# Rows of a selective scan made one chunk ahead, and the sums of its states moved one chunk later

**Profile.** The page is one execution under the profiler, slowest core; times in us unless marked ns, Lnnn a source line. Parts: engine busy times, 40 slices in busy tenths (PEclk is TensorE's granted clock), DMA queues, the critical chain, the costliest instruction groups (busy, mean ns, idle before and its releaser), DMA issues.

```text
span 5527.8 us, 67520 instructions
## 1 busy us (share of the span) xinstructions
PE 3909.1 (71%) x23040; PEld 2568.6 (46%) x23040; DVE 3446.0 (62%) x6145; ACT 2103.3 (38%) x3731; POOL 625.7 (11%) x484
## 2 busy tenths in 40 slices
PE   3577768676677776768676786766777767686766
PEld 2344536354363544536444363543535445364433
DVE  2357576665757657576565756657576575765657
ACT  1243344433335343343433444333353433434343
POOL 0001102011020100102011010110201011020111
PEclk8777788887788887888777887877888888887778
DMA  2110101001010011100001010110100101000100
GB/s 79 26 24 24 28 24 21 8 24 28 24 28 16 12 26 24 28 24 13 17 24 28 24 25 4 24 28 24 28 17 10 26 24 28 24 14 14 24 2 2
DMA packets 65088, 123.29 MB, mean 22 GB/s; under 512 B 9498, under 2 KB 58802, under 8 KB 59954
## 3 DMA queue, kind: packets, MB, share of 16 engines
q1 hardware_dynamic: 64692, 118.27, 8.9%
HBM read 87.83 MB, written 30.41 MB: 21 GB/s over the span
## 4 chain that ended last, share of the span: by engine, by line
issue 37%; PE 36%; DVE 14%; ACT 7%; POOL 3%; DMA 2%; SPq 1%; DVEq 0%; ACTq 0%; POOLq 0%
PE ps_bb L741 5%; DVE sb_hst L1091 4%; PE ps_am L560 4%; PE ps_sc L510 3%; PE ps_bc L717 2%; PE ps_sc L508 2%; PE ps_bc L718 2%; PE ps_bc L719 2%; DMA sb_ks<-part_scratch 2%; PE ps_sc L535 2%; ACT sb_tmp L1373 1%; PE ps_am L562 1%; POOL sb_parts L1611 1%; PE ps_sc L533 1%; PE ps_bc L695 1%
## 5 line engine op out<-in xcount | busy, mean ns | idle before, releaser
L932 DVE TENSOR_REDUCE sb_mx<-ps_sc 128x4 f32<-128x1024 f32 (+1 forms) x384 | 462.9, 1221 | 626.3 <-PE ps_sc L510 621.9
L508 PE MATMUL ps_sc<-sb_mask_qk,sb_identb 128*128 128x128 bf16 x2048 | 469.8, 282 | 520.7 <-DMA sb_ks<-part_scratch 428.1
L695 PE MATMUL ps_bc<-sb_hst,sb_ident 128*128 128x512 f32 x1024 | 620.8, 738 | 257.2 <-DVE sb_hst L1100 256.1
L1091 DVE TENSOR_TENSOR_SCAN sb_hst<-sb_da,sb_dbu 128x1024 f32<-128x1024 f32 x256 | 598.8, 2339 | 0.0
L1373 ACT ACTIVATE sb_tmp<-ps_sc 128x768 f32<-128x768 f32 x512 | 410.7, 810 | 364.4 <-PE ps_sc L541 359.2
L508 PEld LDWEIGHTS ps_sc<-sb_mask_qk,sb_identb 128*128 128x128 bf16 x2048 | 267.8, 133 | 605.5 <-DMA sb_ks<-part_scratch 346.2
L510 PE MATMUL ps_sc<-sb_ks,sb_qs 72*128 72x256 bf16 (+1 forms) x2048 | 490.0, 327 | 0.0
L1621 POOL TENSOR_TENSOR sb_nb_acc<-sb_nb_acc,sb_brow 128x512 f32<-128x512 f32 x256 | 335.3, 1310 | 1218.2 <-ACT sb_brow L1508 1218.2
L695 PEld LDWEIGHTS ps_bc<-sb_hst,sb_ident 128*128 128x128 f32 x1024 | 213.3, 225 | 495.6 <-DVE sb_hst L1100 330.0
L1117 DVE TENSOR_TENSOR sb_dbu<-sb_brow,sb_u 128x1024 f32<-128x1024 f32 x256 | 314.1, 1232 | 205.7 <-ACT sb_brow L1464 203.9
L671 PE MATMUL ps_bb<-sb_bcp,sb_pick 96*128 96x512 bf16 x512 | 228.8, 447 | 233.1 <-ACT sb_x_yn L1464 135.1
(11 more groups left out here) (206 smaller groups left out, 7544.6 us busy)
## 6 DMA issues: line engine op xcount, KB each, us to landing
sb_qs<-part_scratch SPq DMA_DIRECT2D x96, 384.0 KB
sb_ks<-part_scratch SPq DMA_DIRECT2D x96, 384.0 KB
part_scratch<-sb_parts SPq DMA_DIRECT2D x192, 128.0 KB, 2.3
sb_xin<-in_x SPq DMA_DIRECT2D x16, 256.0 KB, 27.2
out_y<-sb_nb_acc SPq DMA_DIRECT2D x16, 256.0 KB, 2.4
sb_da<-in_w SPq DMA_DIRECT2D x1, 1024.0 KB
sb_dbu<-in_gate_up SPq DMA_DIRECT2D x1, 1024.0 KB
sb_hst<-in_gate_up SPq DMA_DIRECT2D x1, 1024.0 KB
```

What stands on the lines that cost most here:

```text
L508: mm(dst[:, (j + 1) * n - P:(j + 1) * n], identb[:, :], mask_qk[:, :], start=True, stop=False, skip_group_check=True)
L695: last = mm(bc.buf("y")[:, d * T:(d + 1) * T], ident[:, :], hsr.buf(use)[:, j * T:(j + 1) * T], start=False, stop=(g == NCH - 1 and j == 1))
L932: V.tensor_reduce(mx[:, 2 * s + qt, h0:h0 + 2 * T // n], sc.buf(use).rearrange("p (h k) -> p h k", k=n), AX.X, ALU.max, negate=True).then_ ...
L1091: V.tensor_tensor_scan(hsr.buf(use), dar.buf(use), dbr.buf(use), 0.0, ALU.mult, ALU.add)\
```

**Timings so far.**

| | before |
|---|---|
| time, median of 3 runs | 5528.89 us (5528.84 to 5535.56) |
| profiled execution: time, span | 5529.57 us, 5527.8 us |
| mean granted TensorE clock | 0.803 of full speed |
| PE busy | 3909.1 us (71%) |
| DVE (VectorE) busy | 3446.0 us (62%) |
| ACT busy | 2103.3 us (38%) |
| POOL busy | 625.7 us (11%) |
| chain that ended last | issue 37%, PE 36%, DVE 14%, ACT 7% |

**Reference program.**

```python
dBu = dt[..., None] * Bm[:, :, None, :] * u[..., None]
def step(h, e):
    da, dbu, c = e
    h = da * h + dbu
    y = jnp.einsum('bdn,bn->bd', h, c)
    return (h, y)
...
y = jnp.moveaxis(ys, 0, 1) + u * D
```

**Patch.**

- The rows of B for `g` 1 are spread and copied ahead of the loop, between the attention steps there. In the loop, a chunk with `d` 0 now handles the C rows of `g + 1`, and a chunk with `d` 1 the B rows of `g + 2`; before, they were the B rows and the C rows of `g + 1`.
- PE sums the states of chunk `c - 1` in chunk `c`, behind its two attention steps and its rows. Before, it summed chunk `c` at the end of chunk `c`.
- The order of uses of `ps_bb` follows.

```diff
-ROWS = 4
+ROWS_FIRST = [(0, k) for k in range(4)] + [(1, 0), (1, 1)]
+ROWS_AT = [[(g + 1 + d, k) for k in ((0, 1) if d else (2, 3)) if g + 1 + d < NCH] for g in range(NCH) for d in range(ND)]
...
+        row_order = ROWS_FIRST + [row for rows in ROWS_AT for row in rows]
...
-                  ["xfT", "router0"] + [("down0", e) for e in range(E0)] + ["ynT", "dbc"] + [("row", g, k) for g in range(NCH) for k in range(ROWS)]
+                  ["xfT", "router0"] + [("down0", e) for e in range(E0)] + ["ynT", "dbc"] + [("row", g, k) for g, k in row_order]
...
                 for g in range(1, 6):
                     front(attend, 0, 0, g)
+                    if g <= 2:
+                        back(spread_row, 1, g - 1)
 
                 for c, (g, d) in enumerate(chunks):
-                    if g + 1 < NCH:
-                        back(spread_row, g + 1, 2 * d)
+                    for row in ROWS_AT[c][:1]:
+                        back(spread_row, *row)
                     for n in SCORES_AT[c]:
                         front(attend, 0, n // (H // 2), n % (H // 2))
-                    if g + 1 < NCH:
-                        back(spread_row, g + 1, 2 * d + 1)
+                    for row in ROWS_AT[c][1:]:
+                        back(spread_row, *row)
+                    if c >= 1:
+                        back(sum_y, c - 1)
                     if c == OUT_AT - 1:
                         front(values_turn, 0, NSEQ - 1, 1)
...
-                    back(sum_y, c)
+                back(sum_y, len(chunks) - 1)
...
                 front(exponent, 0, 0, 1)
+                back(row_copy, 1, 0)
                 back(decays, 0, 0)
                 front(exponent, 0, 0, 2)
+                back(row_copy, 1, 1)
                 back(decays, 0, 1)
...
-                    if g + 1 < NCH:
-                        back(row_copy, g + 1, 2 * d)
+                    for row in ROWS_AT[c][:1]:
+                        back(row_copy, *row)
                     for n in SCORES_AT[c]:
                         front(exponent, 0, n // (H // 2), n % (H // 2))
-                    if g + 1 < NCH:
-                        back(row_copy, g + 1, 2 * d + 1)
+                    for row in ROWS_AT[c][1:]:
+                        back(row_copy, *row)
```

More of the change, by code:

```diff
@@ L292, in ring @@
                         [sem(f"{name}_free{b}") for b in range(len(bufs))], uses, quiet, kept)
+        chunks = [(g, d) for g in range(NCH) for d in range(ND)]
+        row_order = ROWS_FIRST + [row for rows in ROWS_AT for row in rows]
         sc = ring("sc", [ps_sc[:, b, :] for b in range(2)],
@@ L308, in build_program @@
         hid_bufs = [dbu[:, b, :] for b in range(2)]
-        chunks = [(g, d) for g in range(NCH) for d in range(ND)]
         dar = ring("dar", [da[:, b, :] for b in range(2)], chunks)
```

**Estimate beforehand.** VectorE was taken to be in front in the scan's chunk loop; up to 3.2 us lost a pass, two thirds counted, 2.1 us over 15 passes, gave 31 us: 5560 us, range 5512 to 5592.

**Effect.** New time over old: 1.0246, so slower.

| | before | after |
|---|---|---|
| time, median | 5528.88 us (4 runs) | 5666.26 us (5659.87 to 5673.99, 4 runs) |
| ratio, 95% interval | | 1.0246 (1.0228 to 1.0264) |
| span of the profiled execution | 5527.8 us | 5672.2 us |
| mean granted TensorE clock | 0.803 | 0.798 |

What follows compares the result with a forecast made beforehand.

Steps and rivals of the forecast that it cites:

- A new wait takes the place of the old one: Scan's chunk loop: VectorE's 203.9 us of waits for B-row copies vanish; scans wait for PE's sums behind attention steps instead.
- Nothing is gained at the scan of chunk 3 and 1.7 us are lost at the scan of chunk 4: First chunks: one scan could start near 2062.0, no gain; the scan at 2066.67 waits for a sum ending at 2068.4.
- PE's instructions keep their durations: PE in the chunk loop: times taken from the trace before, 0.38 us for a spread and 1.88 us for a sum.
- Up to 1.5 us of delay ahead of the loop: Ahead of the loop: two more 0.38 us spreads and two 0.60 us copies among the exponents delay attention, up to 1.5 us.
- What is lost early is handed on unchanged to the second attention: Loss in the first five chunks delays the second attention's inputs; up to 3.2 us a pass in all.
- A late gain is hidden behind the DMA of the second attention's inputs: Late in the loop: a saving is hidden, as the second attention's next maximum pass waits 8.29 us for DMA.
- Two thirds of the loss, because attention that no longer waits for a sum gives some back: Per pass: of up to 3.2 us lost, 2.1 us counted, as attention steps freed from waiting for sums recover some.
- The strongest way to the other side, PE running ahead far enough for the sums to be in time: Chunk loop: PE's attention runs ahead, keeping some 2 us of 12.7 us a pass: 5500 us; chance of faster 0.17.

**Why the prediction had the direction and the first wait, but not the size.**

The prediction was 5560 us, slower by 31 us; measured were 5666.26 us, slower by 137.4 us (ratio 1.0246, 1.0228 to 1.0264).

**The main cause.** The states of the scan have two buffers, so VectorE may scan a chunk only when PE has summed the chunk two before it. The change put that sum behind two attention steps of the chunk between, and with the rows of B ready early nothing else was in VectorE's way. VectorE's scans then waited 262.2 us for sums, where VectorE's products had waited 203.9 us for copies of B before. A third buffer of states in the changed kernel, with PE's order untouched, took the wait to 0.2 us and the time to 5484.12 us, 0.7% below the kernel before. With the sums put back and the rows left ahead the kernel took 5438.01 us, 1.6% below.

The traces show two things that lengthen the new wait. The attention steps ahead of the sum themselves wait for VectorE's normalisation, which stands behind the scan that waits for the sum before: PE idled 2.75 us there, twice in a pass. And the granted clock of TensorE in the first five chunks of the scan fell from 0.96 to 0.86 in one pass, so the sums of chunks 1 and 3, on which the scans of chunks 3 and 5 waited, took 2.82 and 2.93 us where a sum at full clock takes 1.88 us.

Point by point:

- *A new wait takes the place of the old one.* Right: the wait for copies fell to nothing and the scan waited for PE's sums instead.
- *Nothing is gained at the scan of chunk 3 and 1.7 us are lost at the scan of chunk 4.* The size failed, and this is the step that put the sum of the prediction too low. The prediction took PE's times from the trace of before and only exchanged one instruction. In the new trace scans wait 6.36, 4.26, 1.04 and 5.97 us ahead of chunks 2 to 5 in one pass, against three waits for copies of 4.55, 3.53 and 3.73 us before. The two largest, ahead of chunks 2 and 5, had no term in the prediction. With what these delays do to the attention, the first five chunks take 47.77 us for 40.41 us, 7.4 us more, where at most 3.2 us were expected (1.7 us here and 1.5 us from ahead of the loop).
- *PE's instructions keep their durations.* This was assumed by using 0.38 us for a spread of a row and 1.88 us for a sum, and it failed. For the scan of chunk 3 the trace of before already said otherwise: the spread at 2059.66 took 0.61 us, and the sum that stood behind it took 2.54 us:

```profile
2060.06 2.54 PE L695 MATMUL ps_bc<-sb_hst,sb_ident 128*128 128x512 f32 x4
```

In the changed kernel the granted clock in the first five chunks fell from 0.96 to 0.86. The steps from the last attention scores in chunk 4 to the end of the sum behind them show the price. They took 6.91 us in the changed kernel and 4.53 us in the kernel before with the sums alone moved, for the same 31 matmuls (columns: window, length, busy us of PE, of its weight loads, of DVE, ACT and POOL, granted clock, DMA share, GB/s):

```profile
2132.45:2139.36 6.91, 6.91 (x31) 3.56 (x32) 1.08 (x1) 3.14 (x5) 0.00 (x0) 0.56 0.00 0
```

```profile
2097.16:2101.69 4.53, 4.41 (x31) 2.40 (x32) 0.86 (x1) 2.79 (x5) 0.00 (x0) 1.00 0.00 0
```

- *Up to 1.5 us of delay ahead of the loop.* About right: VectorE's wait for the first transposed attention values grew from 1.24 to 2.59 us in the pass shown. It grew by as much with the rows alone moved (2.59 us), where the whole kernel was faster all the same.
- *What is lost early is handed on unchanged to the second attention.* Half right: it was handed on, and 4.3 us more were added in the next five chunks, a term that the prediction put at nothing. Over the run VectorE's wait for the output of the first attention rose from 10.8 to 27.3 us, and its wait for q and k of the second attention, in chunk 10, from 34.0 to 81.3 us. There PE first idled 3.56 us for the copy of a C row, which in the new order of the rows comes right behind VectorE's product with C of chunk 9 and has to wait for it. Then PE worked at a granted clock of 0.50: the sum of chunk 9 took 3.62 us (1.98 us before) and the projections of q and k 3.75 us (1.98 us before). The sum stood ahead of them before the change too. When they were put ahead of it, an order that the kernel before did not have, the changed kernel took 5624.76 us, 41.5 us less, and the wait fell to 35.1 us. In the kernel before with the sums alone moved, with the changed kernel's order of sum and projections and at full clock, the wait was 25.8 us, so the order alone was not the cost.
- *A late gain is hidden behind the DMA of the second attention's inputs.* The trace agrees: VectorE no longer waited 1.32 us for a copy late in the loop, and PE's wait for the DMA ahead of the second attention's first maximum pass went from 8.29 to 9.60 us in one pass, 1.31 us more.
- *Two thirds of the loss, because attention that no longer waits for a sum gives some back.* This failed, since the attention did not run free: it waits for VectorE's normalisation, which stands behind the scan that waits for the sum. PE idled 2.75 us there, twice in a pass, where it had idled 1.62 and 0.95 us before.
- *The strongest way to the other side, PE running ahead far enough for the sums to be in time*, did not come about with two buffers. With three the sums came in time (0.2 us of waits) and the kernel took 5484.12 us, near the 5500 us that were named for it. The reason is another one, as the scan then needs each sum one chunk later.

What stays open: the sums alone cost 54.7 us, and the rows alone gained 84.4 us, while both cost 137.4 us. The traces show in part why they do not add: with the rows in their old place VectorE waits for copies behind the same steps (181.3 us), and the late sum comes right after the copy. Why the rows ahead make the kernel with late sums slower still, by 80 to 90 us, is shown only in part. Of the 5.4 us by which the first five chunks are longer in the changed kernel than with the sums alone (47.77 against 42.42 us in the passes shown), 2.4 us are the stretch above at the lower clock. How the rest parts between the clock and the delay ahead of the loop was not tried, and neither was what sets the clock in chunk 10.

**What to carry to other kernels.**

An instruction that frees a buffer is on the path of whoever fills the buffer next: before moving it later in an engine's order, count the buffers and see what it will then stand behind, above all if that work itself waits for the engine that needs the buffer. Making operands ready earlier and freeing buffers later look like one idea of decoupling, but here the first alone gained 1.6% and the second undid it and more; try the halves of a change apart. If the later place is wanted, give the buffer one more copy first, which here needed no memory, as a tile that is idle in this stage could serve.

**What the runs showed of the hardware.**

In two kernels PE idled 2.75 us for the same normalisation ahead of the same score of chunk 4. In the kernel before with the sums alone moved it went on at full clock (1.00 of 2.4 GHz over 4.53 us), in the changed kernel at 0.56 over 6.91 us, near its lower level of 1.2 GHz. In chunk 10 the changed kernel idled 3.56 us and went on at 0.50; with the sums alone moved it idled 1.26 us and went on at 1.00. The mean clock of the first five chunks, in one pass each, was 1.00 where no score waited for VectorE (rows alone moved), 0.96 before and 0.86 after the change; with the sums alone moved it was 0.96, although there were two waits of 2.75 us as after the change. The Trainium skill says in "TensorE: Matmul & The Clock Gate", section "HAM oscillation — how this bites in real kernels", that in a kernel whose matmuls come in short bursts with waits for data between them, each wait sent the clock back to its lower level. The traces agree in part: the drop to 0.50 followed the wait of 3.56 us, but the same 2.75 us once came with a lower clock and once did not, so one gap's length alone, as read from the profile, did not decide it here.
